# Value products moved from the odd unit to the even unit, behind the scores, in two attention stages

## What was changed

In the loop over units h of a batch c, the value products of a pair are issued in the even unit, directly behind the scores of the pair h + 2, and not in the odd unit that followed. They are those of the pair of units h - 2 and h - 1, in unit 0 those of the last pair of the batch before. The other engines' code is the same, and so are the waits.

```diff
                         elif h % 2 == 0 and not last:
                             scores(c + 1, h + 2 - UN, 1 - par)
-                        if h % 2 == 1 and h >= 3:
-                            pv(c, h - 3, par)
-                        elif h % 2 == 1 and not first:
-                            pv(c - 1, h - 3 + UN, 1 - par)
+                        if h % 2 == 0 and h >= 2:
+                            pv(c, h - 2, par)
+                        elif h == 0 and not first:
+                            pv(c - 1, UN - 2, 1 - par)
                         transpose_probs(c, h)
                         jobs(h)
                         jobs(h + 0.5)
```

## The computation

```python
# layer 1
scores = jnp.einsum('bqhd,bkhd->bhqk', q * SCALE, k)
attn = jax.nn.softmax(scores, axis=-1)
out = jnp.einsum('bhqk,bkhd->bqhd', attn, v).reshape(B, SQ, INNER)
...
# layer 3
sim = jnp.einsum('bhid,bhjd->bhij', q, k)
attn = jax.nn.softmax(sim, axis=-1)
out = jnp.einsum('bhij,bhjd->bhid', attn, v)
```

## The kernel as it stood

| what | value |
|---|---|
| time, median of three | 6130.37 us (6117.5 to 6135.25) |
| the profiled execution | 6126.67 us, span 6124.5 us |
| TensorE busy, whole span | 4459.9 us (73%) |
| VectorE busy | 3224.4 us (53%) |
| ScalarE busy | 1925.1 us (31%) |

### One profiled run, no edit

The page is one execution under the profiler, slowest core; times in us unless marked ns, Lnnn a source line. Parts: engine busy times, 40 slices in busy tenths (PEclk is TensorE's granted clock), DMA queues, the critical chain, the costliest instruction groups (busy, mean ns, idle before and its releaser), DMA issues. The chain is left out here.

```text
span 6124.5 us, 87481 instructions
## 1 busy us (share of the span) xinstructions
PE 4459.9 (73%) x26392; PEld 3065.0 (50%) x26393; DVE 3224.4 (53%) x7983; ACT 1925.1 (31%) x4388; POOL 1552.2 (25%) x1761
## 2 busy tenths in 40 slices
PE   5999399946928999994548102777797999995905
PEld 4777145424726777763347001455465666663404
DVE  6887466622344555555632333666413555556476
ACT  1333033311204555551112000333312444442271
POOL 3544122221040000005740574333210000000052
PEclk8999576658969999996779555899898999997957
DMA  4332312122220000002028202333200000001001
GB/s 110 78 79 58 97 43 44 40 101 67 63 73 35 6 6 5 6 1 106 8 81 251 73 7 45 71 78 73 46 0 25 6 5 5 5 2 43 0 0 55
DMA packets 235915, 290.45 MB, mean 47 GB/s; under 512 B 45994, under 2 KB 203772, under 8 KB 226466
## 3 DMA queue, kind: packets, MB, share of 16 engines
q1 hardware_dynamic: 185378, 236.16, 15.2%
q0 software_dynamic: 30720, 33.68, 1.9%
q10 hardware_dynamic: 19584, 17.83, 0.8%
HBM read 214.97 MB, written 118.62 MB: 54 GB/s over the span
## 5 line engine op out<-in xcount | busy, mean ns | idle before, releaser
L475 PE MATMUL L2pro<-L2cT,L2wk 128*128 128x256 f32 x128 | 53.0, 589 | 388.5 <-DMA L2cT<-in_ctxT 387.7
L467 DVE TENSOR_REDUCE L1nmax<-L1score 128x2 f32<-128x512 f32 x256 | 174.9, 684 | 232.3 <-PE L1score L362 232.3
L2079 POOL DMA_INDIRECT L1frows<-y_slots,L1fgslot x256 | 261.1, 1020 | 79.0 <-issue 79.0
L1732 POOL DMA_INDIRECT x_slots<-L1fh,L1fslot_of x256 | 252.6, 987 | 79.2 <-issue 79.2
L1025 DVE TENSOR_REDUCE L3nmax<-L3score 128x1 f32<-128x512 f32 x256 | 174.1, 680 | 164.2 <-PE L3score L359 164.2
L1610 PE MATMUL L3fb<-L3fdownT,x 128*128 128x256 f32 x384 | 87.5, 390 | 215.5 <-DVE x L1578 215.3
L1033 ACT ACTIVATE L1prob<-L1score,L1nmax 128x256 f32<-128x256 f32 x512 | 239.3, 479 | 14.4 <-issue 10.2
L2379 DVE TENSOR_REDUCE L0fnmax<-L0fscore 128x2 f32<-128x512 f32 x256 | 173.2, 686 | 133.3 <-PE L0fscore L2541 125.1
L2559 PE MATMUL L0tscore<-L0maskparts,L0ident 128*128 128x256 bf16 x1536 | 240.4, 274 | 0.0
L300 ACT COPY L3pT<-L3ptp 128x512 f32<-128x512 f32 x256 | 150.0, 586 | 282.4 <-PE L3ptp L375 282.2
L475 PEld LDWEIGHTS L2pro<-L2cT,L2wk 128*128 128x128 f32 x128 | 38.2, 312 | 398.1 <-issue 388.1
(11 more groups left out here) (515 smaller groups left out, 12194.2 us busy)
## 6 DMA issues: line engine op xcount, KB each, us to landing
L0ks<-k_parts SPq DMA_DIRECT2D x96, 128.0 KB
L1fwgu<-in_L1fwg SPq DMA_DIRECT2D x64, 192.0 KB, 2.9
L1fwgu<-in_L1fwu SPq DMA_DIRECT2D x64, 192.0 KB, 3.5
L1fwd<-in_L1fwd SPq DMA_DIRECT2D x64, 192.0 KB, 3.6
L2ks<-k_parts SPq DMA_DIRECT2D x96, 128.0 KB
m_slots<-L0fnothing SPq DMA_DIRECT2D x9, 1024.0 KB, 11.2
moe0rows<-m_slots SPq DMA_DIRECT2D x72, 128.0 KB, 2.0
m_results<-moe0y ACTq DMA_DIRECT2D x72, 128.0 KB, 1.7
```

The lines of the kernel that those rows point to most:

```text
L467: return nc.vector.tensor_reduce(nmax[:, p, :], bank[:, :].rearrange("p (t k) -> p t k", t=QT), AX.X, ALU.max, negate=True)
L475: mm = nc.tensor.matmul(bank[:, i * n:(i + 1) * n], w[:, k, m * P:(m + 1) * P], rhs[:, k, :], start=(k == 0), stop=(k == KT - 1))
L1732: nc.gpsimd.indirect_dma_start(dram["x_slots"], bass.IndirectOffsetOnAxis(slot_of[par][:, t, k:k + 1], 0), h[par][:, t, :], None, bounds_c ...
L2079: nc.gpsimd.indirect_dma_start(rows[par][:, t, k, :], None, dram["y_slots"], bass.IndirectOffsetOnAxis(slot_of[par][:, t, k:k + 1], 0), bo ...
```

## Timing with the edit

Change in run time: +1.7%.

The changed kernel takes 6233.89 us (6225.45 to 6237.94, five runs) where the kernel before, on the same chip, took 6123.49 us: a ratio of 1.0173, 95% interval 1.0158 to 1.0188, some 106 us slower. The ratio is taken over all runs, so it is not exactly the quotient of the two medians, which lie 110.4 us apart. The profiled execution has a span of 6231.7 us. The instruction count is the same, 87481.

What follows compares the result with a forecast made beforehand. TensorE at full clock was taken to bound both attention stages. From 6130 us, plus 93 for waits on copies, plus 14 for slower VectorE copies, minus 6 for shared waits, minus 26 for tile-shape changes: 6205 us, range 6155 to 6245.

Steps and rivals of the forecast that it cites:

- That TensorE bounds both stages and its waits are added to the time: Both attention stages: TensorE busy 833.57 of 840 us (layer 1), 797.94 of 830 (layer 3); its waits add to the time.
- That the value products themselves would have their operands: Moved value products, both stages: operands arrive in time, since the scores cover the copy of the last transposes.
- That a pair with both jobs loses 0.3 us: Gap behind the even job: transposes alone leave 0.3 us of its bank's copy open, in seven pairs per batch and layer.
- That scores and value products side by side give back 0.1 us: Changes of tile shape in both stages: 0.1 us saved a pair, 26 us over 256 pairs.
- That a pair without an even job loses 0.8 us: Both transposes back to back on one bank: 0.8 us wait for the copy, one such pair per batch and layer.
- The slower copies on VectorE and the waits that were there already: Jobs with slower VectorE copies may add 14 us, an estimate; shared waits layer 3 already has take off 6.
- The way to the other side: Neighbouring half-array products save 0.5 us a pair, copies mostly hidden: 6080 us; faster by over 0.3% had chance 0.08.

## Review

### Why the prediction was right, and where its sizes were off

**The main cause.** A unit is one 128 x 512 block of scores, and units go in pairs, an even and an odd one; a job is a projection or output product that stands between them on TensorE. The value products used to stand between the even unit's job and the odd unit's job. Both jobs write one PSUM bank, so the second waits for ScalarE's or VectorE's copy of the first (ScalarE's take about 0.6 us). Once the value products had moved up behind the scores, only the odd unit's transposes were left as cover, and TensorE, the engine that bounds both stages, stood still. This is shown by taking that wait away: with a second bank for the jobs and the order of the changed kernel, the kernel took 6140.32 us, 1.0031 of the time before, against 1.0173 for the change as it was made. With half the value products put back between the jobs the waits there vanished as well, and it took 6155.71 us (1.0059). In a pair without an even job the same happens at the one bank of the transposes: there TensorE waits 0.84 us.

**That TensorE bounds both stages and its waits are added to the time: held.** Layer 1 grew by 55.0 us and layer 3 by 48.3 us; TensorE's busy share in layer 1 fell from 99.2% to 94.7%, at the same granted clock of 1.00.

**That the value products themselves would have their operands: held.** In the changed kernel they waited for the copied probabilities twice in layer 1, 1.4 us in all, and twice in layer 3, 1.3 us.

**That a pair with both jobs loses 0.3 us: the step that was too small.** The prediction counted 0.10 us from the even job to its copy and 0.65 us of copy, less 0.49 us of transposes. The idle time in the trace is indeed 0.24 to 0.30 us in layer 1. But the wait costs 0.51 us: the pair takes 7.07 us with it and 6.56 us in the same order without it. From one start to the next, the odd transposes go from 0.44 to 0.85 us and the odd job from 1.82 to 1.92 us. The 0.10 us was read in the kernel before, from the start of the value products behind the job (2308.14) to the copy (2308.24). Transposes behind a job start 0.09 us sooner (1.73 us behind the job's start, not 1.82), and the copy begins 0.20 us after them (2340.93 to 2341.13). So from the start of the odd transposes it is 0.20 us to the copy, 0.60 to 0.65 us of copy and 0.05 us to the odd job, 0.85 to 0.90 us, against 0.44 us that the transposes take there with no wait. The further 0.10 us is the odd job, which is longer behind a wait. The idle time leaves out this 0.10 us and the 0.16 us by which the transposes would otherwise overlap the job.

**That scores and value products side by side give back 0.1 us: right in kind, too small.** It is 0.15 us (6.71 less 6.56). The orders tried bear this out. A pair is, in turn, work for the full array, for its two row halves (scores) and for its two column halves (value products), and the time goes with how often the shape changes in a pair:

| order in a pair with both jobs | changes of shape | idle us | pair, us |
|---|---|---|---|
| value products beside the scores, two job banks | 3 | none | 6.56 |
| the kernel before | 4 | none | 6.71 |
| half of them beside the scores, half between the jobs | 5 | none | 6.86 |
| value products beside the scores (the change) | 3 | 0.25 | 7.07 |
| value products behind the even transposes | 4 | 0.24 | 7.26 |

Each change of shape costs about 0.15 us where nothing waits. The Trainium skill, TensorEngine Tiling (Array Packing), section Key Properties, says that "Changing tiling mode (not just tile) drains the TensorE". By that rule the rows should step with the count of changes, and this case's traces agree: 6.56, 6.71, 6.86. Layer 3's pair without any job agrees too: 3.26 us in the kernel before, with four changes (5348.83 to 5352.09), and 3.11 us with two banks for the transposes, with three. Layer 1's pair without an even job does not, 4.98 and 4.95 us in the same two kernels. There the eight transposes of the second kernel take 1.05 us rather than 0.49 + 0.44, and VectorE's division for the later four ends in between (2342.60), so a short wait may hide the saving; no run takes it away.

**The net of both**: forecast 0.3 - 0.1 = 0.2 us a pair, measured 0.51 - 0.15 = 0.36 us. There are eleven such pairs in a batch over the two layers, leaving out three in which one of the jobs turns a tile (transposes the normalised input). So the error is 11 x 16 x 0.16 = 28 us, as much as lies between the forecast 75 us and the 103 us by which the stages grew.

**That a pair without an even job loses 0.8 us**: it lost 0.88 us net (4.98 to 5.86) against a forecast of 0.8 less 0.1. Over both layers this is 6 us more than forecast.

**The slower copies on VectorE and the waits that were there already**: forecast +14 and -6 us. The 14 us go here to the three pairs with a turned tile, where the longest VectorE copies stand. One lost 0.39 us (layer 1, unit 8: 5.79 to 6.18), one lost 0.64 us (layer 3, unit 8) and one even gained: layer 3's pair of units 2 and 3 went from 6.51 or 6.61 us to 6.19 us, as its waits for VectorE of before (0.23, 0.25 and 0.16 us) are gone from its timeline. The forecast for the three, 0.2 us each and the 14 us, is 1.5 us a batch, and the traces have 0.66 us; it was 13 us too high, and the 6 us taken off are then in that figure.

Together the misses are 28 + 6 - 13 + 6 = 27 us, the distance between the forecast and the measured growth. That the one estimate was 13 us too high hid a third of what the others had too low; that is luck.

The pairs account for the growth: in layer 1, 6 x 0.36 + 0.39 + 0.88 = 3.43 us a batch, by 16 batches 55 us, as measured; in layer 3, 5 x 0.37 + 0.64 + 0.88 - 0.37 = 3.0 us, by 16 batches 48 us, as measured.

**The way to the other side**, neighbouring half-array products that save 0.5 us a pair with the copies mostly hidden, did not come about. The copies were not hidden, and where an edit hides them, the saving is 0.15 us rather than 0.5. Even then the kernel with two job banks took 1.0031 of the time before: the waits at the transposes bank remain (0.84 us for the pair without an even job), so do those at turned tiles, and the single bank of the value products adds 4.8 us of waits in layer 1.

### What to carry to other kernels

Before moving a block of work on the engine that bounds the kernel, ask what it was covering where it stood: between two users of one PSUM bank there has to be work of that engine as long as the copy of the bank. Here 0.44 us of transposes were too little and 1.07 us of work left no wait. Price a new wait by the pair's whole length and not by the idle time of the profile; here 0.25 us of idle was 0.51 us of time. Put differently tiled products next to each other only where another bank, or other work, keeps the cover: with two job banks the same order took 1.0031 of the time before, with one 1.0173.

### What the runs showed of the hardware that was not expected

- A short wait costs TensorE more than its idle time: 0.25 us idle was 0.51 us of time. Of the rest, 0.16 us is overlap lost between the transposes and the job behind them, and 0.10 us a longer job, whose line is 1.99 us long behind the wait and 1.89 us without. The ends of matmuls are modelled in the profile, so the 0.51 us, taken from starts, is surer than its parts. The wait is not needed for the longer line: a job straight behind the value products, with no wait, has a line of 2.00 us too.
- A change between the full array, row halves and column halves costs about 0.15 us in a pair with both jobs (6.56, 6.71 and 6.86 us for three, four and five changes).
- Freeing a bank isn't free: with one bank for the value products, layer 3 waited 0.99 us for VectorE's copy in the very pair behind the one that had gained 0.8 us.
